# Cross-attention and mixture of experts on one core: constants ahead of the pairs, weight rounding late, tile numbers on GpSimd, and half of the second norm's variance by squares on ScalarE

## What was changed

- The second norm of a pair needs the variance of its two tiles. Before, VectorE makes both with `bn_stats` and `bn_aggr`. Now VectorE does tile 0 alone, and ScalarE sums the squares of tile 1. For this the residual carries one more column, minus the row's mean over sqrt(D), which comes out of the attention matmul (one more column in `wgT`, `wv_sb`, `bv_sb`, `v_sb`, `x1`); GpSimd reads the mean from it.
- GpSimd makes all routing constants ahead of the pairs and not in steps 0 to 8. ScalarE scales `iota_slot` ahead of the pairs and not in steps 4 and 5. The memset of `gathered` goes behind the pairs.
- ScalarE rounds the first expert's weights in steps 14 to 21 and not in steps 8 to 15.
- The tile numbers of the one-hots (`tokens_hot[..., 1]`) are multiplied on GpSimd for the first three chunks, and on VectorE only for the last. `gate_rows` goes from VectorE to GpSimd.

```diff
 GpSimd
-            const(pool.memset(gathered[:], 0.0))
+            def token_tiles(chunk, k):
+                pool.wait_ge(tile_hot_made, 2 * chunk + k + 1)
+                if chunk > 1:
+                    pool.wait_ge(hot_free, 2 * (chunk - 2) + k + 1)
+                pool.tensor_tensor(tokens_hot[:, chunk % 2, k, 1], tile_hot[:, chunk % 2, k], tile_no[...].to_broadcast([P, NT, CH]), ALU.mult).then_inc(token_tiles_made, 1)
+            def gate_rows(batch):
+                pool.wait_ge(ginv_made, batch)
+                pool.tensor_tensor(rows[:, first:first + 2, :, D:ROW]..., gexp[:, 4 * (batch - 1):4 * batch]..., inv, ALU.mult).then_inc(rows_gated, 1)
+            for part in (2, 0, 1, 3, 4, 5, 6, 7, 8):
+                routing_constants(part)
             def step1(s):
-                if s < 9:
-                    routing_constants(s)
...
                     pool.wait_ge(mv2_made, p + 1)
+                    pool.wait_ge(ssq2_made, p + 1)
...
-                    pool.tensor_scalar(nmean2[:, r], mv2[:, r, :, 0], -1.0, 0.0, ALU.mult, ALU.add).then_inc(var2_made, 1)
+                    pool.tensor_scalar(nmean2[:, r], x1[:, p % X1, :, ROW], float(D) ** 0.5, 0.0, ALU.mult, ALU.add).then_inc(var2_made, 1)
...
+                if batch_due(s, 1) is not None:
+                    gate_rows(batch_due(s, 1))
+                for k in range(TOP_K):
+                    if routing_due(s, 3 + k) is not None:
+                        token_tiles(routing_due(s, 3 + k), k)
             for s in range(STEPS):
                 step1(s)
+            token_tiles(CHUNKS - 2, 1)
+            gate_rows(TILES // 4)
+            pool.memset(gathered[:], 0.0).then_inc(gathered_zeroed, 1)
 ScalarE
+            act.wait_ge(routing_consts, 1)
+            for k in range(TOP_K):
+                act.activation(iota_slot[:, k], iota_odd[:], ACT.Copy, scale=(0.5 / P, -0.5 / P)[k]).then_inc(iota_scaled, 1)
...
+                if due(s, 4):
+                    p = s - 4
+                    act.wait_ge(x1_made, p + 1)
+                    if p > 1:
+                        act.wait_ge(var2_made, p - 1)
+                    act.activation(squares2[:, p % 2], x1[:, p % X1, 1, 0:D], ACT.Square, scale=float(D) ** -0.5, bias=x1[:, p % X1, 1, ROW:XW], accum_out=mv2[:, p % 2, 1, 1:2]).then_inc(ssq2_made, 1)
...
-                if 8 <= s < 16:
+                if s >= STEPS - 8:
                     (w1_high or w2_high of one eighth)
 VectorE
-                    for t in range(2):
-                        ins = dve.bn_stats(stat2[:, p % 2, t], x1[:, p % X1, t, 0:D])
-                    ins.then_inc(stats2_made, 1)
+                    dve.bn_stats(stat2[:, p % 2, 0], x1[:, p % X1, 0, 0:D]).then_inc(stats2_made, 1)
...
-                    for t in range(2):
-                        ins = dve.bn_aggr(mv2[:, p % 2, t], stat2[:, p % 2, t])
-                    ins.then_inc(mv2_made, 1)
+                    dve.bn_aggr(mv2[:, p % 2, 0], stat2[:, p % 2, 0]).then_inc(mv2_made, 1)
...
-                tile_numbers(chunk, k)
+                if chunk < CHUNKS - 1:
+                    ins.then_inc(hot_made, 1)      # after slot_ones
+                else:
+                    tile_numbers(chunk, k)
...
-                if gated is not None:
-                    gate_rows(gated)
 TensorE
-                        ins = pe.matmul(ps_att[t][:, 0:ROW], pT[:, p % 2, :], v_sb[:, p // PB, t], start=True, stop=True)
+                        ins = pe.matmul(ps_att[t][:, 0:XW], pT[:, p % 2, :], v_sb[:, p // PB, t], start=True, stop=True)
...
+                pe.wait_ge(token_tiles_made, min(2 * chunk + k + 1, 2 * (CHUNKS - 1)))      # in add_to_table
```

More of the change, by code:

```diff
@@ L64, in xattn_moe @@
     XW = ROW + 1
+    EW = E + 1
     XR = 8
@@ L134, in xattn_moe @@
         wk_sb = tmp("wk_sb", [P, 2, D])
-        wv_sb = tmp("wv_sb", [P, 2, ROW])
+        wv_sb = tmp("wv_sb", [P, 2, XW])
         ctx_sb = tmp("ctx_sb", [P, 2, 2 * P])
@@ L142, in xattn_moe @@
         bv_wide = tmp("bv_wide", [P, KD, P])
-        bv_sb = tmp("bv_sb", [P, ROW])
+        bv_sb = tmp("bv_sb", [P, XW])
         wqT = tmp("wqT", [P, KD, D])
@@ L149, in xattn_moe @@
         c_sb = tmp("c_sb", [P, B * KEYS])
-        v_sb = tmp("v_sb", [P, B, 2, ROW])
+        v_sb = tmp("v_sb", [P, B, 2, XW])
         wg_sb = tmp("wg_sb", [E, D])
@@ L154, in xattn_moe @@
         wg_mid = tmp("wg_mid", [E, D])
-        wgT = tmp("wgT", [P, KD, E])
+        wgT = tmp("wgT", [P, KD, EW])
         x_sb = tmp("x_sb", [P, XR, 2, XW])
@@ L160, in xattn_moe @@
         ssq = tmp("ssq", [P, 2, 2])
+        squares2 = tmp("squares2", [P, 2, D], BF16)
         var1 = tmp("var1", [P, 2, 2])
@@ L168, in xattn_moe @@
         pT = tmp("pT", [P, 2, P])
-        x1 = tmp("x1", [P, X1, 2, ROW])
+        x1 = tmp("x1", [P, X1, 2, XW])
         stat2 = tmp("stat2", [P, 2, 2, 6])
@@ L235, in xattn_moe @@
         xg_copied = sem("xg_copied")
+        ssq2_made = sem("ssq2_made")
         ssq_made, var1_made, rstd1_made = sem("ssq_made"), sem("var1_made"), sem("rstd1_made")
@@ L250, in xattn_moe @@
         mean_col_made = sem("mean_col_made")
+        gathered_zeroed = sem("gathered_zeroed")
+        token_tiles_made = sem("token_tiles_made")
         same_choice_made = sem("same_choice_made")
@@ L451, in routing_constants @@
                     pool.affine_select(out=later[:], in_=later[:], compare_op=ALU.is_gt, fill=0.0, base=0, pattern=[[CH * E, CHUNKS], [CH * E, TOP_K], [1, CH * E]], channel_multiplier=-1).then_inc(routing_consts, 1)
+            def token_tiles(chunk, k):
+                pool.wait_ge(tile_hot_made, 2 * chunk + k + 1)
+                if chunk > 1:
+                    pool.wait_ge(hot_free, 2 * (chunk - 2) + k + 1)
+                pool.tensor_tensor(tokens_hot[:, chunk % 2, k, 1], tile_hot[:, chunk % 2, k], tile_no[:, k, CH * chunk:CH * (chunk + 1)].rearrange("p (o n) -> p o n", o=1).to_broadcast([P, NT, CH]), ALU.mult).then_inc(token_tiles_made, 1)
+            def gate_rows(batch):
+                first = 2 * (batch - 1) % RR
+                pool.wait_ge(ginv_made, batch)
+                inv = ginv[:, batch % 2].rearrange("p (t o) -> p t o", o=1).to_broadcast([P, 4, E])
+                pool.tensor_tensor(rows[:, first:first + 2, :, D:ROW].rearrange("p n t e -> p (n t) e"), gexp[:, 4 * (batch - 1):4 * batch].rearrange("p t e -> p t e"), inv, ALU.mult).then_inc(rows_gated, 1)
+            for part in (2, 0, 1, 3, 4, 5, 6, 7, 8):
+                routing_constants(part)
             def step1(s):
-                if s < 9:
-                    routing_constants(s)
                 if due(s, 1):
@@ L479, in step1 @@
                     pool.wait_ge(*stored(p))
-                    pool.tensor_scalar(rows[:, p % RR, 0], x1[:, p % X1, 0], rstd2[:, r, 0:1], shift2[:, r, 0:1], ALU.mult, ALU.add).then_inc(rows0_made, 1)
+                    pool.tensor_scalar(rows[:, p % RR, 0], x1[:, p % X1, 0, 0:ROW], rstd2[:, r, 0:1], shift2[:, r, 0:1], ALU.mult, ALU.add).then_inc(rows0_made, 1)
+                if batch_due(s, 1) is not None:
[3 more added lines that the diff above has]
+                        token_tiles(routing_due(s, 3 + k), k)
             for s in range(STEPS):
                 step1(s)
+            token_tiles(CHUNKS - 2, 1)
+            gate_rows(TILES // 4)
+            pool.memset(gathered[:], 0.0).then_inc(gathered_zeroed, 1)
+            pool.wait_ge(gathered_zeroed, 1)
             def unit_tokens(it, u):
@@ L626, in step1 @@
                     act.wait_ge(*stored(p))
[L627 to L630, removed]
+                    act.activation(rows[:, p % RR, 1], x1[:, p % X1, 1, 0:ROW], ACT.Identity, scale=rstd2[:, p % 2, 1:2], bias=shift2[:, p % 2, 1:2]).then_inc(rows1_made, 1)
                 if batch_due(s, 0) is not None:
@@ L637, in step1 @@
                         token_rows(routing_due(s, 3 + k), k)
-                if 8 <= s < 16:
-                    if s == 8:
+                if s >= STEPS - 8:
+                    i = s - (STEPS - 8)
+                    if i == 0:
                         act.wait_ge(w1_in, 16)
-                    if s == 12:
+                    if i == 4:
                         act.wait_ge(w2_in, 16)
-                    (w1_high, w2_high)[s // 4 - 2](0, 0, s % 4)
+                    (w1_high, w2_high)[i // 4](0, 0, i % 4)
             for s in range(STEPS):
@@ L723, in _ @@
             dve.memset(wv_sb[CR:P, 1, :], 0.0).then_inc(padded, 1)
+            dve.memset(wgT[:, :, E:EW], -float(D) ** -1.5).then_inc(padded, 1)
             dve.memset(zeros_bf[:], 0.0).then_inc(zeroed, 1)
@@ L750, in _ @@
             dve.tensor_copy(a_sb[:, :, :, KEYS:KEYS + E], g_ps.rearrange("p (k o e) -> p k o e", k=KD, o=1).to_broadcast([P, KD, B, E])).then_inc(small_copied, 1)
-            dve.tensor_copy(wgT[:], g_ps.rearrange("p (k e) -> p k e", k=KD)).then_inc(small_copied, 1)
```

(28 more changed lines are left out.)

## What the kernel has to compute

```python
x = x + xattn(layernorm(x), ctx)      # x (4,1024,256), ctx (4,64,192); softmax over 64 keys
# and then a mixture of experts on layernorm(x):
gates = softmax(xf @ Wg.T)            # 8 experts, 4096 tokens
topw, topi = top_k(gates, 2)
C = int(round(2 * T * 1.05 / 8))      # places per expert, given out in order of tokens
buf = zeros((E, C + 1, D)).at[e_ord, pos].add(x_disp)[:, :C]
h = gelu(einsum('ecd,edh->ech', buf, W1) + b1)
y = einsum('ech,ehd->ecd', h, W2) + b2
out = einsum('tk,tkd->td', topw within capacity, y of the token's two places)
x = x + out
```

## Where the time went without the edit

| | |
|---|---|
| time, median of 3 runs | 552.37 us (550.52 to 553.11) |
| the profiled execution, its time and its span | 552.28 us, 550.5 us |
| mean granted TensorE clock | 0.959 |
| busy share of the span: PE, DVE, ACT, POOL | 92%, 58%, 45%, 48% |
| first prologue matmuls to first residual `x1` | up to 24.2 us |
| last residual `x1` begins | 89.57 us |
| `slot_token` made (the table is ready) | 109.30 us |
| first expert matmul (L1284) | 117.22 us |

### Its profile

How to read it: one execution, slowest core, us unless ns; L and a number is a source line. 1 busy time by engine, 2 the same in 40 slices (tenths; PEclk the granted TensorE clock), 3 DMA queues, 4 the chain that set the end, 5 groups by cost and what they waited for, 6 DMA issues and landing times. The chain is left out here.

```text
span 550.5 us, 11269 instructions
## 1 busy us (share of the span) xinstructions
PE 508.2 (92%) x3575; PEld 480.1 (87%) x3577; DVE 320.9 (58%) x910; ACT 249.8 (45%) x597; POOL 262.6 (48%) x309
## 2 busy tenths in 40 slices
PE   5998876899999999999999999999999999999960
PEld 4876653489999999999999999999999999999960
DVE  4578978846655575556556646664566556645410
ACT  1688953334453454445444534543454344443310
POOL 5578654070354535554544544454445464542332
PEclk8999995599999999999999999999999999999995
DMA  7646433144444245224441552445245223321221
GB/s 220 210 134 187 144 117 138 40 100 157 104 87 101 38 117 135 46 48 111 121 62 33 121 128 43 99 74 119 47 115 125 50 42 54 49 44 14 30 23 20
DMA packets 41777, 50.18 MB, mean 91 GB/s; under 512 B 6167, under 2 KB 37495, under 8 KB 41743
## 3 DMA queue, kind: packets, MB, share of 16 engines
q0 software_dynamic: 14944, 18.05, 19.8%
q1 hardware_dynamic: 25439, 31.18, 18.0%
q10 hardware_dynamic: 1360, 0.53, 0.4%
HBM read 32.14 MB, written 17.59 MB: 90 GB/s over the span
## 5 line engine op out<-in xcount | busy, mean ns | idle before, releaser
L532 POOL DMA_INDIRECT out_dram<-y_out,unit_token x72 | 119.3, 1658 | 200.9 <-DMA out_dram<-y_out,unit_token 101.1
L669 ACT ACTIVATE h_f<-bank,b1T 128x384 f32<-128x384 f32 (+1 forms) x192 | 107.1, 559 | 193.7 <-PE bank L1288 192.4
L1030 DVE CAST h_hi<-h_f 128x384 fp32r<-128x384 f32 (+1 forms) x192 | 71.8, 374 | 172.4 <-ACT h_f L669 171.3
L1305 PE MATMUL bank<-w_hi,h_hi 128*128 128x256 f32 (+1 forms) x576 | 164.2, 285 | 0.0
L1307 PE MATMUL bank<-w_hi,h_lo 128*128 128x256 f32 (+1 forms) x576 | 162.2, 282 | 0.0
L1306 PE MATMUL bank<-w_lo,h_hi 128*128 128x256 f32 (+1 forms) x576 | 162.1, 281 | 0.0
L1284 PE MATMUL bank<-in_hi,w_hi 128*128 128x384 f32 (+1 forms) x384 | 125.5, 327 | 0.1
L1288 PE MATMUL bank<-in_lo,w_hi 128*128 128x384 f32 (+1 forms) x384 | 125.3, 326 | 0.0
L1285 PE MATMUL bank<-in_hi,w_lo 128*128 128x384 f32 (+1 forms) x384 | 125.3, 326 | 0.0
L1306 PEld LDWEIGHTS bank<-w_lo,h_hi 128*128 128x128 f32 (+1 forms) x576 | 104.5, 182 | 0.7
L1307 PEld LDWEIGHTS bank<-w_hi,h_lo 128*128 128x128 f32 (+1 forms) x576 | 104.8, 182 | 0.0
(11 more groups left out here) (161 smaller groups left out, 546.0 us busy)
## 6 DMA issues: line engine op xcount, KB each, us to landing
w_raw<-in_L_ffn_W_dram SPq DMA_DIRECT2D x16, 1024.0 KB, 5.5
rows_scratch<-rows SPq DMA_DIRECT2D x8, 528.0 KB
out_dram<-x SPq DMA_DIRECT2D x16, 256.0 KB
x_sb<-in_x_dram SPq DMA_DIRECT2D x15, 256.0 KB, 3.5
out_dram<-y_out,unit_token POOLq DMA_INDIRECT x72, 3.9
b_wide<-in_L_ffn_b_dram SPq DMA_DIRECT2D x8, 128.0 KB, 3.2
gathered<-rows_scratch,unit_token POOLq DMA_INDIRECT x63, 3.1
wq_sb<-in_L_xattn_Wq_dram ACTq DMA_DIRECT2D x1, 256.0 KB, 3.8
```

Source lines behind the costliest of these rows:

```text
L532: pool.indirect_dma_start(out[:, :], bass.IndirectOffsetOnAxis(ap=unit_token[0:n_rows, u, j:j + 1], axis=0), y_out[0:n_rows, j, :], None, ...
L669: act.activation(h_f32[:, chunk % 3, 0:N], ps_up[chunk % 3][:, 0:N], ACT.Gelu, bias=cols(b1T, HC * e + c, 1)).then_inc(gelu_made, 1)
L1030: dve.tensor_copy(h_hi[u % 2][:, c, 0:N], h_f32[:, chunk % 3, 0:N]).then_inc(h_hi_made, 1)
L1305: pe.matmul(to, hi, w2_hi[par][:, c, :], start=(c == 0), stop=False)
```

## Forecast, written ahead of the run

It took VectorE as nearest to pacing the first 110 us from about 48 us on, with a TensorE-bound expert stage only starting earlier. About 2 us mid-pairs plus 3 in drain and tail gave 5 us: 547.3 us, range 543.5 to 551.5.

## Measured

Change in run time: +0.66%.

The kernel after took 555.3 us (median of 7 runs, 553.35 to 555.48), the kernel before 551.45 us over the runs made beside it. The ratio is 1.0066, with a 95% interval of 1.0052 to 1.0081: slower by about 3.6 us.

A forecast was written before the change was run, and what follows sets the result against it.

The forecast's parts named there:

- VectorE comes nearest to setting the pace: From about 48 us in the first 110 us: VectorE busy 7.6 of 8 us mid-pairs, 7.1 in the tail.
- six products of 0.45 us leave VectorE: Tile-number products in the pairs and tail: 2.7 us less VectorE busy time, four of the products counted in drain and tail.
- 2 us are gained between 48 and 80 us: Middle of the pairs: about 2 us of the 5 saved, capped by ScalarE's load near 4 us a step.
- 3 us in the drain: Drain and tail, VectorE nearly alone: about 3 us from last pairs' bn work, four tile-number products and three gate products.
- the halved variance: Second norm, per pair: VectorE loses one bn_stats of 0.41 us and one bn_aggr of 0.16, 9.1 us busy time.
- the constants end before the first pair needs GpSimd: Start of the kernel: GpSimd's constants finish in time; nothing counted as gained for the first pairs.
- the strongest way to the other side: Pairs: GpSimd's norm waits for ScalarE's square, ScalarE paces from the first pair; about 3 us added, 555.5 us; slower 0.06.

## Afterwards

### Why the prediction was wrong

**The main cause.** The change moved six products of one-hot tiles with tile numbers from VectorE to GpSimd. Made alone on the kernel before, this move made it slower by 0.82% (555.6 us). Taken back out of the kernel after, it gave 550.1 us in place of 555.3, a ratio of 0.9981 to before in place of 1.0066. So about 4.7 us of loss come from this one move, and without it the change is a small gain.

**Where the 4.7 us go.** One price was measured alone, and the rest is what is left of the sum.
- Presence on GpSimd: with the six products made once more on GpSimd, for nobody, the kernel of 550.1 us (products back on VectorE) rose by 0.29%, 1.6 us. Six VectorE operations were drawn out by 4.6 us in all; about a third of that reached the time. The 1.6 us also hold what the products delay in GpSimd's own list. A small VectorE operation that starts beside a product ends with it: 1.19 us for a subtraction on 32 columns that takes 0.19. This agrees with what the Trainium skill says in "SBUF — State Buffer", section "Who interferes with whom": a VectorE instruction with two inputs in SBUF contends with a GpSimd instruction that reads SBUF, and the one that issues second is blocked until the first ends. For the products the trace agrees, in both directions: a product that started during VectorE's `slot_hot` took 1.53 us for 1.15. For GpSimd's smaller operations it does not: beside one of 0.69 us on 2 columns, with both inputs in SBUF, an operation of VectorE kept its 0.23 us in the profile of before.
- The rest, about 3 us by difference, is put down to TensorE waiting for them. A product takes 1.15 us and stands behind the norm in GpSimd's list, so TensorE idled 1.40 us before the first table matmuls and 0.94 us in the drain, in the middle of the sixteen that stand ahead of the next chunk's places. Those sixteen took from 85.72 to 91.19 us, 5.5 us, where they took 4.4 with the products back on VectorE. From the third chunk's places to the last chunk's VectorE then needed 8.5 us for 7.6, with two of its operations drawn out by 1.7 us. In these two profiled executions, of which neither has a fall of the clock between 64 and 74 us, the table comes 2.9 us apart (109.96 and 107.05), and these two stretches are about 2 us of it.
- A fall of the clock comes on top in some executions: six of the seven runs of the kernel after took 554.95 to 555.48 us at mean clocks of 0.951 to 0.954, the profiled one 553.35 us at 0.955. In four of the five profiled kernels in which TensorE waits for the products, the granted clock fell to 0.5, its lower level of 1.2 GHz, for 3.4 or 6.8 us between 64 and 74 us, beginning 0.3 to 3 us after that wait ended (an estimate from windows of 2 us); the profile of the kernel after is the fifth, with the longest wait and no fall; in the three kernels in which it does not wait for them (before, the one with the products back, the one with the unread products) it stayed at 1.00, 2.4 GHz, there. By two executions of the same program up to the table, one such fall puts the table 2.4 us later. With fillers (matmuls on zeros that keep TensorE busy) ahead of the table matmuls the kernel after was 2.3 us faster (552.9 us), though its profiled execution still shows a fall, a shorter one. That the wait brings on the fall is therefore supported and not settled.

**The prediction, step by step.**
- That VectorE comes nearest to setting the pace, so that what it loses is time gained (busy 7.6 of 8 us in the pairs, 7.1 in the tail): right that VectorE was the busiest engine there, and the last residual did come 2.9 us earlier in the profiles. But 1.9 us of this was there at the first residual (22.31 against 24.20 us), where the profile of before shows a clock of 0.79 between 8 and 16 us and every other profile 1.00. The kernel before with only the products moved has its first residual at 22.52 us, so nearly all of the lead at the start is that fall of the clock and not the constants made ahead.
- That six products of 0.45 us leave VectorE, and four of them count in the drain and the tail: this is the step that failed. They were taken as work that VectorE is rid of, at no cost to any engine. What GpSimd does beside VectorE came to 5.7 us of drawn-out VectorE operations in the profile (0.75 of it from a memset moved into the tail), and TensorE was given a new wait. The sum had no term for this: what a product takes on GpSimd, what it holds up, and who waits for it. Measured, the move costs 4.5 to 4.7 us where the forecast had it as a gain.
- That 2 us are gained between 48 and 80 us and 3 us in the drain, with the halved variance as the largest part: oversized. With the variance of both tiles put back on VectorE the kernel took 554.0 us, ratio 1.0058, the same within the intervals as with the squares on ScalarE. All parts but the products together gave 0.19%, 1.0 us; forecast were 5 us with the products, and more than 2 of them without. Part of the 1.0 us may be the fall of the clock at the start, which no profile but that of before shows. In the kernel with all parts but the products the last residual is 2.5 us earlier than before once the 1.9 us of the start are left out, and the table 0.4 us. What is freed turns into a wait: VectorE waits 2.36 us for the places of the third chunk, which stand behind 16 table matmuls (4.36 us) in TensorE's list, where it waited 0.58 before:

```profile
84.88 4.36 PE L1256 MATMUL bank<-tokens_hot,slot_hot 128*128 128x144 bf16 x16
...
89.69 0.40 PE L1249 MATMUL bank<-later,tile_counts 128*128 128x256 bf16 x1 [0.25 <-ACT tile_counts L606]
```

```profile
90.13 0.29 DVE L863 TENSOR_TENSOR picked<-bank,hot 128x128 f32<-128x128 f32 x1 [2.36 <-PE bank L1249]
```

- That the constants end before the first pair needs GpSimd: right. They end at 15.1 us, and GpSimd then waits 2.1 us for the first squares.
- That the strongest way to the other side is ScalarE becoming the pace from the first pair, 555.5 us: the time (555.3 us) was met by luck, and the reason was wrong. The run with the squares taken off ScalarE was no faster beyond the interval, and with squares and late rounding kept and only the products put back the kernel took 550.1 us.

### What to carry to other kernels

Work moved from VectorE to GpSimd need not relieve VectorE. Price it by GpSimd's own duration, look for VectorE operations with two SBUF inputs beside it where it is a long one (1.15 us here), and ask which engine now waits for the slower producer. Busy time saved on an engine counts only up to the next engine's list: follow the first wait behind it before adding the saving up. A profiled execution can be 1 to 2 us off the median of its kernel through one fall of the clock, so compare the clock by window before reading a difference of that size.

### What the runs showed of the hardware

- VectorE and GpSimd hold each other up for whole instructions: VectorE's operations with two inputs in SBUF that started beside a GpSimd product on 576 columns, more than 0.1 us before its end, took 0.64 to 1.40 us for 0.16 to 0.45, while a `TENSOR_REDUCE` beside the same product kept its 0.17 us. In the kernel after:

```profile
87.64 1.15 POOL L462 TENSOR_TENSOR tokens_hot<-tile_hot,tile_no 128x576 bf16<-128x576 bf16 x1
```

```profile
87.98 0.17 DVE L902 TENSOR_REDUCE gmax<-rows 128x4 f32<-128x32 f32 x1
88.09 0.18 DVE L979 BATCH_NORM_AGGREGATE mv<-stat 128x2 f32<-128x6 f32 x1
88.19 0.64 DVE L908 TENSOR_TENSOR gsub<-rows,gmax 128x32 f32<-128x32 f32 x1
```

- Not every GpSimd operation does this. In the profile of before, one on 2 columns, also with two inputs in SBUF, had VectorE's operation run inside its 0.69 us at the usual length, and beside GpSimd's norm on 264 columns (0.61 us from 76.18 us) one kept its 0.19 us. No run shows how large a GpSimd operation must be to hold VectorE up:

```profile
68.29 0.69 POOL L464 TENSOR_TENSOR rstd<-var,minus_half 128x2 f32<-128x2 f32 x1
```

```profile
68.36 0.23 DVE L812 SCALAR_TENSOR_TENSOR rest<-hot,gexp 128x64 f32<-128x64 bf16 x1
```

- A GpSimd memset, which reads nothing, held up VectorE too, but only the `TENSOR_SCALAR` with one SBUF input, and not the operation with two ahead of it. It ran from 100.29 to 102.38 us:

```profile
100.95 0.29 DVE L868 TENSOR_REDUCE count<-picked 128x16 f32<-128x128 f32 x1
101.27 0.17 DVE L869 SCALAR_TENSOR_TENSOR slot<-count,choice 128x16 f32<-128x16 f32 x1
101.48 0.92 DVE L870 TENSOR_SCALAR tile_of<-slot 128x16 bf16<-128x16 f32 x1
```

The same section of "SBUF — State Buffer" in the Trainium skill counts `tensor_scalar` among the operations that can enter a two-port mode and then contend with GpSimd; the 0.92 us agree with that, and no run here shows the mode.

- Eight table matmuls took 2.25 us at either level of the clock (at 1.00 near 71 us, at 0.50 near 97 us of the kernel after), while eight score matmuls took 1.01 us at 1.00 in that profile and 1.82 at 0.50 in another execution of the same instructions.
